# A two-layer graph attention kernel: the next unit's products of maxima move into the unit's sums on TensorE

## The diff under test

In the loop over the units of the two attention passes, from the second unit on, `mosts` of the next unit is no longer issued ahead of `sums_of` the unit but inside it: behind the eighth of its twelve chunk matmuls. The first unit, and the last four units of a pass, stay as they are. `sums_of` had the option already.

```diff
@@ -2130,9 +2130,11 @@
                     fronts(p, c.plus(1))
                     if not c.below(1):
                         heads(p, n - 1, c.plus(-1))
-                    mosts(n + 1, c.plus(1))
-                    sums_of(n, c)
-                    if not c.below(1):
+                    if c.below(1):
+                        mosts(n + 1, c.plus(1))
+                        sums_of(n, c)
+                    else:
+                        sums_of(n, c, mosts_of_next=True)
                         turn_row(p, c.plus(-1))
```

## The program it belongs to

```python
def _gat(x, src, dst, W, att_src, att_dst, bias, n):
    xw = (x @ W).reshape(n, H, D)                       # H = 4 heads, D = 64
    a_src = jnp.einsum('nhc,hc->nh', xw, att_src)
    a_dst = jnp.einsum('nhc,hc->nh', xw, att_dst)
    logits = jax.nn.leaky_relu(a_src[src] + a_dst[dst], NEG_SLOPE)
    m = jax.ops.segment_max(logits, dst, num_segments=n)
    ex = jnp.exp(logits - m[dst])
    s = jax.ops.segment_sum(ex, dst, num_segments=n)
    alpha = ex / (s[dst] + EPS)
    msg = xw[src] * alpha[..., None]
    out = jax.ops.segment_sum(msg, dst, num_segments=n)
    return out.mean(axis=1) + bias

h = _gat(x, src, dst, W1, att_src1, att_dst1, b1, n) + (x @ lW1 + lb1)
h = jax.nn.relu(h)
out = _gat(h, src, dst, W2, att_src2, att_dst2, b2, n) + (h @ lW2 + lb2)
```

## The kernel as it stood

| | before |
|---|---|
| device time, median of 3 runs (lowest to highest) | 7278.27 us (7274.11 to 7278.69) |
| the profiled execution's own time | 7275.0 us |
| its span | 7273.1 us |
| TensorE matmul busy | 3963.8 us (54%), 21983 instructions |
| VectorE busy | 3733.6 us (51%) |
| ScalarE busy | 2920.3 us (40%) |
| POOL busy | 4430.5 us (61%) |
| mean granted TensorE clock | 0.583 of full speed |

### Profiler output for the unedited kernel

The page is one execution under the profiler, slowest core; times in us unless marked ns, Lnnn a source line. Parts: engine busy times, 40 slices in busy tenths (PEclk is TensorE's granted clock), DMA queues, the critical chain, the costliest instruction groups (busy, mean ns, idle before and its releaser), DMA issues. The chain is left out here.

```text
span 7273.1 us, 86432 instructions
## 1 busy us (share of the span) xinstructions
PE 3963.8 (54%) x21983; PEld 3694.8 (51%) x21983; DVE 3733.6 (51%) x9512; ACT 2920.3 (40%) x5694; POOL 4430.5 (61%) x4701
## 2 busy tenths in 40 slices
PE   4444454454444355555555555555666666666666
PEld 4444444444444344444444444445666666666666
DVE  4333333333333444444444444446777777777777
ACT  2222222222222144444444444444555555555555
POOL 4666666666666556666666666646666666666663
PEclk6655555555555555555555555555555555555555
DMA  5322222222222122222222222222222222222221
GB/s 119 61 52 52 52 52 52 54 53 52 52 52 52 40 52 56 57 56 55 55 55 55 55 55 55 55 56 66 75 75 74 74 74 77 75 74 74 74 75 47
DMA packets 329060, 444.76 MB, mean 61 GB/s; under 512 B 138904, under 2 KB 230454, under 8 KB 328400
## 3 DMA queue, kind: packets, MB, share of 16 engines
q0 software_dynamic: 150112, 217.86, 15.6%
q10 hardware_dynamic: 25824, 132.87, 5.9%
q1 hardware_dynamic: 153040, 93.06, 5.0%
HBM read 407.90 MB, written 39.55 MB: 62 GB/s over the span
## 5 line engine op out<-in xcount | busy, mean ns | idle before, releaser
L1076 POOL DMA_INDIRECT rows<-tab,idx_now x4653 | 4392.2, 944 | 2752.7 <-issue 1627.8
L1383 DVE TENSOR_SCALAR share_prev<-psum,prev_all 128x4 f32<-128x4 f32 x258 | 57.2, 222 | 2248.6 <-remote 2240.9
L2088 PE MATMUL psum<-share,rows 128*65 128x132 f32 (+10 forms) x6240 | 1178.7, 381 | 0.0
L2183 PE MATMUL psum<-own,hot_t 112*128 112x64 f32 x3126 | 699.9, 422 | 865.2 <-DVE mix L1549 747.9
L2183 PEld LDWEIGHTS psum<-own,hot_t 112*128 112x128 f32 x3126 | 677.1, 331 | 892.7 <-issue 648.0
L2088 PEld LDWEIGHTS psum<-share,rows 128*65 128x65 f32 x6240 | 1094.2, 224 | 5.7
L1753 ACT ACTIVATE sums<-psum 65x448 f32<-65x448 f32 x260 | 140.1, 539 | 2045.3 <-remote 2036.8
L2199 PE MATMUL psum<-hot,prob 128*128 128x112 f32 x3126 | 666.9, 406 | 31.4 <-issue 31.4
L2115 PE MATMUL psum<-w_next,turned 65*112 65x72 f32 x262 | 83.6, 422 | 1095.5 <-ACT turned L1757 1095.4
L2199 PEld LDWEIGHTS psum<-hot,prob 128*128 128x128 f32 x3126 | 647.0, 317 | 31.1 <-issue 30.9
L2115 PEld LDWEIGHTS psum<-w_next,turned 65*112 65x112 f32 x262 | 58.2, 282 | 1122.9 <-ACT turned L1757 946.9
(11 more groups left out here) (246 smaller groups left out, 6541.9 us busy)
## 6 DMA issues: line engine op xcount, KB each, us to landing
rel_t<-rel_row ACTq DMA_DIRECT2D x128, 672.0 KB
rows<-tab,idx_now POOLq DMA_INDIRECT x4653
rel_t<-rel_runs ACTq DMA_DIRECT2D x64, 672.0 KB
own<-tab SPq DMA_DIRECT2D x262, 63.0 KB
cut<-cut_row SPq DMA_DIRECT2D x130, 120.2 KB
tab<-row SPq DMA_DIRECT2D x131, 112.0 KB
tab<-row SPq DMA_DIRECT2D x131, 63.0 KB
own<-tab SPq DMA_DIRECT2D x131, 56.0 KB
```

What stands on the lines that cost most here:

```text
L1076: nc.gpsimd.indirect_dma_start(rows_of[p][:, G * c.s + j, 0:D] if raw else rows_of[p][:, G * c.s + j, :], None, x if raw else halves[p], b ...
L2088: done = nc.tensor.matmul(summed[:, :, LO[j]:HI[j]], rows_g[:, at + j, 0:D + 1], of[:, j, :, 0:SUBS[j]], start=not opened, stop=j == chunk ...
L2183: done = nc.tensor.matmul(added3[:, j, :], hot_t[k][:, P * j:P * j + P], own3[c.s][:, 0:D], start=True, stop=True)
```

## Timing with the edit

The edit cost 5.2% of the run time.

The changed kernel takes 7648.96 us, median of 9 runs (7634.59 to 7700.14), the kernel before 7277.7 us, median of 10: a ratio of 1.0518, 95% interval 1.0500 to 1.0535. The change makes the kernel 5.2% slower. The range of the forecast, 7268 to 7290 us, is missed by 359 us; the time lies near the one that the forecast gave to the strongest way against it, 7600 us.

What follows compares the result with a forecast made beforehand. POOL's gathers were taken to set the pace in both attention passes. Gained on the path 0, lost 0, with some 5 us either way at the passes' starts and ends: no change, 7278 us, range 7268 to 7290.

Steps and rivals of the forecast that it cites:

- the strongest way against it: Attention passes: a hidden chain ties the sums' copy to the logits, 1.3 us on some 250 units, 7600 us; slower: 0.11.
- Gathers set the pace, at 18 us a unit: Both attention passes: POOL's twelve gathers a unit set the pace, 17.9 and 18.0 us a unit.
- The logits slip by 1.3 us and none of it lies on the path: VectorE's logits and the exponentials slip about 1.3 us, off the path, as TensorE idles 9.49 us before its next matmul.
- The sums end where they did: TensorE's sums begin about 0.6 us earlier and end where they do now, less 0.3 us.

## Afterwards

### Why the prediction was wrong

The forecast was no change: 7278 us, with a chance of 0.11 for slower by over 0.2%. The kernel became 5.2% slower.

**The main cause.** While POOL issues its twelve gathers of a unit, semaphore updates that TensorE makes reach the other engines late: in the two kernels by a median of 4 to 11 us behind the modelled end of the work where that end falls 4.0 to 10.6 us behind the first gather, and by 0.01 us where it falls up to 3.4 us behind it. Before the change a unit's fronts (the transposes that VectorE's scans wait for), heads (the products that VectorE makes the row from) and maxima (the products that the logits wait for) were done within about 4 us of the first gather, and of what the next steps wait for only the sums and the row's transpose right behind them were held. POOL waited for the update of the sums, which gave 18.0 us a unit. With the maxima inside the sums the logits are made only when the hold ends. The row, the next fronts and the next heads follow from there, and end 4.7 to 8 us behind the first gather, inside the hold. Their updates then lag by 4.4 to 10.6 us (medians), the scans start late, the maxima come late, and the last third of the sums stands behind them and is handed out at about 0.7 us an instruction. The sums end 17.4 us behind the first gather in the first attention pass and 19.8 us in the second, where they ended at 8.7 and 8.8 us, and POOL starts its next gathers later: 18.46 and 20.57 us a unit instead of 17.97 and 18.03.

That the gathers bring the lags about, and most of the loss with them, is shown by leaving ten of twelve out in both orders: 5339.9 us with the maxima ahead of the sums and 5438.0 us with them inside. The two orders are 98 us apart, not 371 us, and no update of fronts, heads, maxima or sums has a median lag over 0.01 us, while in the edge pass of the same traces, which kept its twelve gathers, two updates of TensorE still lag by 3.4 and 3.7 us. The 98 us lie in the second attention pass alone (12.55 against 11.69 us a unit; in the first the changed order is faster). There 2.6 us with table loads, square root and scaling lie between the start of the exponentials and the row that TensorE turns. With the maxima late less of TensorE's sums is left to fill them: its wait for the row grew from 1.2 to 3.2 us in the units read. That this also makes up a quarter of the 371 us is not shown, since with two gathers other work sets the length of a unit.

Point by point:

- *Gathers set the pace, at 18 us a unit.* Half right for the kernel before. With eight gathers instead of twelve the first attention pass went from 17.97 to 12.54 us a unit. But twelve gathers fill 14.7 us of the 18, and POOL stood about 3.3 us in every unit waiting for the sums, so gathers and compute were closed in one loop. A POOL that waits each time for TensorE was a sign that TensorE's side was not free of charge.
- *The logits slip by 1.3 us and none of it lies on the path, as TensorE idles 9.49 us before its next matmul.* This is the step that failed. The idle time was read as slack, although what ended it was open: the copy of the sums waited for something the trace calls "remote" until 9 us behind the sums' matmuls. An unexplained wait is no slack. The trace's semaphore updates, which the forecast did not look at, show that it was the sums' own update, at 1519.94 against an end at 1510.8. Had that been seen, the question would have been which other updates the change pushes behind 4 us. The exponentials slipped not by 1.3 but by 13.7 us: they started 6.6 us behind the first gather of the twelve and start 20.3 us behind it now, in the units read from the first pass.
- *The sums end where they did.* They end 9 to 11 us later, as their last third waits for the maxima, and those for a scan whose go-ahead is held.
- *The strongest way to the other side: a chain that the records hide puts the slip on each unit, 7600 us.* This was the right place to look, and close in size, but not in kind. The loss is no smooth function of the slip. With the maxima only four chunks into the sums the loss was 4.9%, all of it in the second pass (20.87 us a unit; 18.03 in the first). It was priced at a tenth of the chances because every visible row showed slack, and those rows had a 9 us hole in them.

TensorE's order by itself is not bad. With a pause of 4.6 us on POOL ahead of the gathers of each unit the changed order took 7596.3 us and the order before 7919.3 us. In the second pass the pause put the end of the changed order's sums 2.1 us behind the next first gather, where their update was prompt (0.01 us), and that of the old order's sums 5.4 us behind it, where it was held (11.77 us). Which order is the faster one thus turned with POOL's timing alone.

The Trainium skill, in "Perfetto Trace Analysis", section "Summary: the profiler window per engine type", says that for TensorE the profiler shows an estimated end and hides the actual one and the propagation of the semaphore. The trace agrees: in a unit of the kernel before the sums end in its rows at 1510.8, and their update stands at 1519.94.

A stall of instruction fetch would be another reading of matmuls handed out one by one. The Trainium skill, in "Runtime: NRT & Kernel Launch", section "Instruction fetch mechanics", says that a taken branch outside the fetched pages forces a fetch by DMA. The DMA view of the kernel before, 1000 to 2000 us, has no packet of the instruction queues; the first pass of the changed kernel has none between 341 and 2281 us either. Of the kernel before, these are all the queues:

```profile
q0 software_dynamic: 21398, 24.70, 15.5%
q10 hardware_dynamic: 3584, 19.27, 6.2%
q1 hardware_dynamic: 17856, 8.42, 3.5%
```

What stays open is what in the chip holds the updates while gathers are issued. Both the number of gathers and their timing move it; leaving gathers out also leaves out their DMA traffic, and no run here tells the two apart. The ends of TensorE's rows are modelled, so it is not shown either whether the update alone came late or the completion of the work too; in the unit of the kernel before, thirteen later matmuls had started 8.7 us ahead of the sums' update. When the held stretch begins is not explained: the row's transpose was still prompt 4 to 5 us behind the first gather in the changed kernel and 6.7 us behind it with the pause. The clock fell from 0.583 to 0.544 of full speed with the change, and no run separates what that alone costs. It cannot be the main cause: with the pause on POOL the changed order also ran at 0.544 and was 4% faster than the old order, at 0.577.

### What to carry to other kernels

Idle time may be counted as slack only when the trace says what ended it. Where it says "remote" long after the supposed releaser's end, look at the times of the semaphore updates before pricing a move. Where POOL issues long runs of gathers, note for each handshake of TensorE how long after the first gather it falls: here moving one by 1 to 2.4 us cost 5%. And where two engines wait for each other by turns, try the change again with the other's timing shifted, since its sign may turn.

### What the runs showed of the hardware that was not expected

- In both attention passes of the two kernels, TensorE's semaphore updates lag by a median of 4.2 to 10.6 us when the instruction ends 4.0 to 10.6 us behind the first of POOL's twelve indirect gathers, and by 0.01 us at 3.4 us or less. In the kernel before, all late ones come out 2.4 to 2.8 us behind the end of the last gather; in the changed kernel about half do (490 of 923, 2.0 to 2.8 us), most of the others earlier. Updates by VectorE and ScalarE in the same stretch were prompt: TensorE's maxima started 0.05 us behind the scan they wait for, at 1511.71.
- In that stretch TensorE's sequencer, in the changed kernel, handed out matmuls and weight loads without any semaphore about 0.7 us apart (1513.31, 1514.02, 1514.74, 1515.45), where in the kernel before the same kind stood 0.1 to 0.2 us apart.
- With two gathers a unit in the kernel before, the mean granted clock from 600 to 1100 us was 0.73 of full speed, a mix of its two levels (1.2 and 2.4 GHz), with TensorE busy for 406 of 500 us. In the changed kernel with twelve gathers it was 0.53, nearly all of it at 1.2 GHz, at 268 of 500 us.
